# An audio tower on one core: what the weight folding, the bias transposes and the bias additions wait for

## The edit

The load of the query and key biases signals the semaphore of the folded weights, and the fold waits for that one alone. The six transposes of the first expert bias leave the fold and follow the first value product; the two copies of their result leave the prologue of VectorE and stand in the first turn of its loop. The wait for the other small loads stands after these copies on VectorE, and before the first gate product on TensorE; GpSimd's stays where it was. In the routing's end, the four additions of the second expert bias become a function that is called in two pairs, with the copy of the first transposed rows between them, and the first up product no longer waits for the additions.

```diff
-        N_SMALL = 6
+        N_SMALL = 5
...
-            act.dma_start(qkb_sb[:, :], qk_b).then_inc(s_small, 16)
+            act.dma_start(qkb_sb[:, :], qk_b).then_inc(s_qkvw, 16)
...
+            def copy_bias():
+                dve.wait_ge(s_bias, 1)
+                biases = w_blocks[:, :, BIAS:STAGE].rearrange("p e q -> p q e")
+                d.tensor_copy(biases[:, 0:IC, :], ps_bias[:, 0:IC, :])
+                d.tensor_scalar(biases[:, IC:2 * IC, :], ps_bias[:, IC:2 * IC, :], 1.0, None,
+                                ALU.add).then_inc(s_biasc, 1)
+
             dve.wait_ge(s_const, 2)
-            dve.wait_ge(s_small, 16 * N_SMALL)
-
             dve.wait_ge(s_foldc, 4)
             d.tensor_scalar(clip_mask[:, :], clip_mask[:, :], fold_1[:, :], None, ALU.add).then_inc(s_mask_c, 1)
             dve.wait_ge(s_mask_c, 1)
-            dve.wait_ge(s_bias, 1)
-            biases = w_blocks[:, :, BIAS:STAGE].rearrange("p e q -> p q e")
-            d.tensor_copy(biases[:, 0:IC, :], ps_bias[:, 0:IC, :])
-            d.tensor_scalar(biases[:, IC:2 * IC, :], ps_bias[:, IC:2 * IC, :], 1.0, None, ALU.add).then_inc(s_biasc, 1)
...
                 if i < TILES:
                     copy_key(i)
+                if i == 0:
+                    copy_bias()
+                    dve.wait_ge(s_small, 16 * N_SMALL)
...
-            dve.wait_ge(s_base, TILES)
-            for q in range(4):
+            def add_bias2(q):
+                if q == 0:
+                    dve.wait_ge(s_base, TILES)
                 dve.wait_ge(s_b2, q + 1)
...
+            add_bias2(0)
+            add_bias2(1)
             copy_xT(0)
+            add_bias2(2)
+            add_bias2(3)
             copy_xT(1)
...
                 product(ps_fold_1, lambda c: qkb_sb[:, c:c + 1].to_broadcast([HK, TT]),
                         lambda c: qkb_sb[:, HC + c:HC + c + 1]).then_inc(s_fold, 1)
+
+            def turn_bias():
                 pe.wait_ge(s_b1, 16)
...
             def gate(i):
+                if i == 0:
+                    pe.wait_ge(s_small, 16 * N_SMALL)
                 pe.wait_ge(s_tTc, i + 1)
...
             for i in range(AHEAD):
                 embed(i)
-            pe.wait_ge(s_small, 16 * N_SMALL)
-            pe.wait_ge(s_qkvw, 16)
+            pe.wait_ge(s_qkvw, 32)
             pe.wait_ge(s_const, 6)
             fold_weights()
...
                 if i < TILES:
                     value(i)
+                if i == 0:
+                    turn_bias()
...
                 pe.wait_ge(s_xTc, j + 1)
-                if j < 2:
+                if j == 1:
                     pe.wait_ge(s_b2c, 2)
```

## What the kernel has to compute

```python
h = einsum('bnf,ef->bne', patches(x), W) + b            # 960 tokens, 1440 features -> 192
n = layernorm(h)
q, k, v = split(n @ W_qkv + b_qkv)
h = h + softmax(q @ k.T / sqrt(192)) @ v                # attention inside each clip of 15 tokens
x2 = layernorm(h)
t = x2 * rsqrt(mean(x2*x2) + 1e-5) * norm_scale
top_vals, top_idx = top_k(t @ gate_w.T + gate_b, 4)     # 4 of 16 experts
u = t @ mlp1_w[e].T + mlp1_b[e]                         # 192 -> 768, glu and linear halves
a = swiglu(u)                                           # clipped at 7
y = a @ mlp2_w[e].T + mlp2_b[e]                         # 384 -> 192
return h + x2 + sum over the 4 experts of softmax(top_vals) * y
```

## Where the time went without the edit

| | before |
|---|---|
| time, median of 3 runs | 284.13 us (283.76 to 285.02) |
| the profiled execution: its time, its span | 283.49 us, 281.7 us |
| mean granted TensorE clock | 0.909 of full |
| busy: TensorE, VectorE, ScalarE, GpSimd | 249.8, 162.4, 112.0, 158.3 us |
| TensorE busy, 20 to 32 us | 8.89 of 12 us |
| TensorE busy, 32 to 70 us | 38.00 of 38 us |
| TensorE busy, 83 to 92 us | 5.18 of 9 us |
| TensorE busy, 110 to 280 us | 161.12 of 170 us |

### One profiled run, no edit

One profiled execution on the slowest core, in us unless ns is written; L12 is line 12 of the kernel. 1 busy time (PEld: TensorE's weight loads), 2 busy tenths in 40 slices (PEclk: granted clock), 3 DMA queues, 4 the chain that ended last, 5 costly groups with the idle time before them and its releaser, 6 DMA issues. The chain is left out here.

```text
span 281.7 us, 6117 instructions
## 1 busy us (share of the span) xinstructions
PE 249.8 (89%) x1950; PEld 228.9 (81%) x1950; DVE 162.4 (58%) x575; ACT 112.0 (40%) x201; POOL 158.3 (56%) x169
## 2 busy tenths in 40 slices
PE   4737999999865789999999999999999999999960
PEld 3726999999853469898999999999999999899950
DVE  1220146666778943766666666666666666666640
ACT  0100112222420741655555555556464645555320
POOL 4001013544657973377766676776766686665552
PEclk9985699999965556999999999999999999999995
DMA  7999999999210026033433343433233343434000
GB/s 259 281 304 344 304 357 282 385 238 362 58 36 20 9 51 173 22 61 59 70 69 59 51 64 57 71 55 55 54 63 60 61 69 54 69 42 61 6 1 0
DMA packets 22985, 33.09 MB, mean 117 GB/s; under 512 B 7234, under 2 KB 15930, under 8 KB 22954
## 3 DMA queue, kind: packets, MB, share of 16 engines
q1 hardware_dynamic: 12654, 21.47, 25.0%
q0 software_dynamic: 8640, 9.24, 19.2%
q10 hardware_dynamic: 1660, 1.98, 2.5%
HBM read 27.93 MB, written 6.21 MB: 121 GB/s over the span
## 5 line engine op out<-in xcount | busy, mean ns | idle before, releaser
L502 POOL DMA_INDIRECT out<-ln_all,put_row x45 | 71.3, 1584 | 32.7 <-SPq L395 17.9
L863 DVE TENSOR_SCALAR x_sb<-bank,x_sb 128x128 f32<-128x128 f32 x135 | 39.1, 345 | 55.7 <-PE bank L1118 55.7
L1113 PE MATMUL bank<-x_sb 128*128 128x128 f32 x540 | 68.9, 278 | 0.0
L1113 PEld LDWEIGHTS bank<-x_sb 128*128 128x128 f32 x540 | 65.2, 195 | 0.0
L493 POOL DMA_INDIRECT xg_all<-t_rows,get_row x45 | 44.5, 988 | 28.4 <-ACT ln_all L630 14.6
L1135 PE MATMUL bank<-w_sb,tokw 128*128 x270 | 56.0, 343 | 2.6 <-DVE tokw L880 1.3
L618 ACT COPY x_sb<-w_sb 128x1158 f32 x45 | 51.9, 1158 | 12.8 <-issue 11.6
L624 ACT ACTIVATE x_sb<-x_sb 128x384 f32<-128x384 f32 x45 | 23.6, 524 | 70.4 <-DVE x_sb L863 70.4
L1135 PEld LDWEIGHTS bank<-w_sb,tokw 128*128 128x128 f32 x270 | 42.7, 189 | 8.9 <-issue 4.9
L1118 PE MATMUL bank<-x_sb 64*128 64x128 f32 x540 | 43.0, 292 | 0.0
L1118 PEld LDWEIGHTS bank<-x_sb 64*128 64x128 f32 x540 | 34.2, 190 | 5.5 <-issue 0.2
(11 more groups left out here) (147 smaller groups left out, 222.3 us busy)
## 6 DMA issues: line engine op xcount, KB each, us to landing
w_sb<-in_w SPq DMA_DIRECT2D x24, 384.0 KB, 14.7
x_sb<-in_x SPq DMA_DIRECT2D x7, 660.0 KB, 14.4
w_sb<-in_w SPq DMA_DIRECT2D x16, 288.0 KB, 13.6
t_rows<-hn_all SPq DMA_DIRECT2D x8, 90.0 KB, 2.0
xg_all<-t_rows,get_row POOLq DMA_INDIRECT x45, 3.1
out<-h SPq DMA_DIRECT2D x1, 720.0 KB, 5.8
out<-ln_all,put_row POOLq DMA_INDIRECT x45, 3.5
tokw<-in_tok_w ACTq DMA_DIRECT2D x1, 480.0 KB, 5.7
```

Of the source, the lines that this page charges most:

```text
L502: g.indirect_dma_start(out=out_rows, out_offset=bass.IndirectOffsetOnAxis(ap=put_row[:, m:m + 1], axis=0), in_=ysb[m % YS], in_offset=None ...
L863: ins = d.tensor_scalar(glu[j % 2][:, c], ps_glu[j % 2][:, c], bias[:, m:m + 1], LIMIT, ALU.add, ALU.min)
L1113: t.matmul(outs[p][:, m * SLOTS:(m + 1) * SLOTS], w[:, p * I + m * 128:p * I + (m + 1) * 128], x_t[:, 0, :], start=(m == 0), stop=False, s ...
```

## A guess before measuring

TensorE was taken to bound the stretch where the change's first part acts. A lead of about 5.4 us less 1.7 us for the clock, with zero for the bias additions, gave 284.1 - 3.7 = 280.4 us, range 278.2 to 282.6 us.

## Timing with the edit

Run time went up by 0.81%.

The changed kernel takes 286.82 us (median of 8 runs, 285.76 to 291.28) against 284.51 us for the kernel before on the same chip (283.61 to 285.09). The ratio is 1.0081, with a 95% interval of 1.0051 to 1.011: slower by 0.8%. The 291.28 us is an execution in a slower state of the chip, which the ratio leaves out.

What follows compares the result with a forecast made beforehand.

Steps and rivals of the forecast that it cites:

- the lead: TensorE after the early fold: 9 to 10 us ahead, shrinking to about 5.4 us at the wait for tile 7.
- when tile 7 is there: Tile 7's load: issued at 44.56 us, median 14.4 us to land, there at about 59 us; TensorE waits some 4 us.
- The clock: Embedding after the wait for tile 7: the clock probably drops once more, and a half-clock embedding gives back 1.7 us.
- the forecast gain: Whole kernel: net about 3.7 us faster, from 284.1 to 280.4 us.
- The queue: Load of tile 7: issued at 44.56 us by a queue that the change does not touch.
- The fold's own operands: Start of the fold: query and key biases land at about 17.3 us, so it starts about 5.8 us sooner.
- The reordered bias additions: End of the routing: priced at zero, as the copy moved ahead has nothing to copy any sooner.
- The way named as the strongest to the other side: Rest of attention: clock stays at 1.2 GHz after tile 7's wait, giving back all 5.4 us; 284.3 us, not faster.

## Looking back

### Why the prediction was wrong

The forecast was 280.4 us, faster than before; the kernel took 286.82 us against 284.51 us, slower by 0.8%.

**The main cause.** The early fold puts TensorE 9.5 us ahead, but TensorE needs token tiles 6 and 7 that the sync queue brings behind expert weights, on DMA engines that are busy all the time. In the changed kernel it waited 3.57 and 6.55 us for them, and the clock fell in both waits, which lengthened the two embeddings by 1.66 and 2.46 us. These four sum to 14.2 us, more than the lead. So tile 7 was embedded from 66.50 us, not from 63.86 us, and 2.46 us more slowly: these two make up the 5.1 us by which the profiled execution is longer. With both tiles issued one group of expert weights earlier, the changed kernel took 273.01 us, against 284.21 us for the kernel before; that order alone, without the early fold, took 284.15 us.

**The step that failed: when tile 7 is there.** To find how long TensorE would wait, the prediction took the median over all seven token tiles, 14.4 us from issue to landing, and came to 58.5 to 59 us, so 5.4 us of the lead would stay. The kernel before's trace already held the transfer itself: issued at 44.56 us, 17.7 us to landing, there at 62.3 us, used at 63.86 us. By this trace the loads allowed a lead of 1.6 us at most. The median mixes tiles from an almost empty queue (8.0 us for the first) with those that queue behind expert weights. A wait for tile 6 was not in the prediction. The trace before hardly gave it away: there tile 6 landed at 46.9 us, and the changed kernel wanted it at 47.5 us, but it came only at 51.0 us.

**The clock was mis-sized.** The prediction let it fall once, and charged 1.7 us. It fell twice, and the last embedding, the one that counts, took 6.20 us in place of 3.74 us: 2.46 us. In a second trace, of the change without its reordered bias additions, it was 5.55 us, so 1.81 us. With extra products that filled the two waits the clock stayed up and this embedding took 3.84 us, but the start stayed as late (66.39 us), and the kernel took 286.51 us, still slower than before. With tile 7 at the 62.3 us of the kernel before, a start 1.6 us sooner would have been used up by the clock: by estimate from these numbers the net is about nothing with the 1.7 us of the prediction, and a loss of 0.2 to 0.9 us with the measured values. So these two terms take away the forecast gain, but not the whole of the measured loss. The clock was back at its full level (1.00, the 2.4 GHz) from 72 us on. The Trainium skill says in "TensorE: Matmul & The Clock Gate", section "HAM oscillation", that a wait for DMA between bursts of products can make the next burst begin throttled; this trace agrees, with a granted clock of 0.50 from 52 to 54 us and from 66 to 70 us, behind the two waits.

**A term that was missing: the tile came later.** The queue was taken as untouched by the change. In three traces with the early fold (the changed kernel, the change without its reordered additions, and the changed kernel with extra products in the waits) tile 7 landed at 65.4 to 66.4 us, in two with the late fold and the same order of loads at 62.3 and 63.2 us. Of the 5.1 us in the profile, 2.64 us are the later start. That a busier TensorE slows the loads is not borne out: in the trace without the reordered additions the bytes moved by 44 us equal those of the kernel before (13.79 against 13.75 MB, summed from the GB/s of 2 us stretches), although TensorE ran at full clock from the fold on. The traces part between 46 and 54 us: 1.85 to 2.04 MB moved with the early fold, 2.32 and 2.53 MB with the late one. There the changed kernel, whose TensorE stood still for 3.57 us, moved 1.86 MB, and the one with extra products in the waits, whose TensorE was busy, 1.85 MB. What stretched the transfers there stays open; part may be scatter.

**What was right.** The fold's own operands came early: it started at 18.13 us, where 17.3 us was forecast. The lead was 9.47 us at tile 3 (27.39 instead of 36.86 us), where 9 to 10 us was forecast. That it fits so closely is in part luck: the fold started 5.0 us sooner instead of 5.8 us, and the fold and what follows it gained 4.5 us instead of some 4 us. The reordered bias additions, priced at zero, are worth zero: with these additions reordered and nothing else changed the kernel took 284.02 us, ratio 0.9996 (0.997 to 1.0021). The change without them took 287.26 us, ratio 1.0139 (1.0086 to 1.0193). The way named as the strongest to the other side, no gain because the wait for tile 7 leaves the clock low through the rest of attention (284.3 us), came nearest to the outcome, but not by its mechanism: the clock was low for part of one embedding behind each wait, and the late landing took the lead.

### What to carry to other kernels

Before a wait is taken away, list the next transfers that the engine will need with their own landing times, tile by tile: while the order of the loads stays, the smallest slack among them is the most that the change can gain, and a median over an early and a loaded queue hides it. An early part that outruns its loads can end later than a late one that never waits, here by 2.64 us because the awaited tile landed 4.1 us later, for a reason that stays open, and by 2.46 us because TensorE's clock had fallen in the wait. Move the limiting loads ahead together with the wait: here the two were worth nothing, or less, one by one, and 11 us together.

### What the runs showed of the hardware

Token tile 7, behind expert weights in a busy queue, took 17.2 to 19.2 us from issue to landing in every run with the old order of loads, whether issued at 44.56 or 47.61 us; with the tiles moved ahead it took 18.4 us (issued at 33.59 us) and, with the late fold, 15.5 us (issued at 35.23 us). What moved the landing by 14 us was the earlier place in the queue (52.0 us instead of 66.4 us, both with the early fold). The Trainium skill says in "DMA: Bandwidth & Descriptors", section "Queues, rings and completion order", that each DMA engine takes the descriptors of one ring in order; these landings fit that.

The throughput of the full DMA engines was not even: about 390 to 420 GB/s in some stretches and 180 to 250 GB/s in others, with a DMA share of 1.0 in both. The changed kernel moved 182 GB/s from 48 to 50 us and 388 GB/s from 54 to 56 us.
